# Linear attention: the rate of q from ScalarE's squares instead of VectorE's statistics

## The edit

VectorE's statistics of q, their tiles and the call are removed. ScalarE squares the two tiles of the bank and accumulates each row's sum into the column that GpSimd's common rate function reads. ScalarE does this just before it normalizes q. The buffer for the unused squares grows by two tiles of 16-bit floats.

```diff
-        stat_q = sb("stat_q", [P, NT, 6])
-        mv_q = sb("mv_q", [P, NT, 2])
-        junk_act = carve([P, 6, D], F16)
+        junk_act = carve([P, 8, D], F16)
...
             def q_rstd(b):
-                need(pool, c_qss, b + 1)
-                ch.step(pool_.tensor_tensor(sq_q[:, 1, :], mv_q[:, :, 1], eps6[:, 0:NT], ALU.add))
-                ch.wait()
-                pool_.tensor_tensor(sq_q[:, 0, :], sq_q[:, 1, :], half[:, 0:NT], ALU.pow).then_inc(c_qr, 1)
+                rstd(sq_q[:, :, :], c_qss, b + 1, c_qr)
...
-            def q_stats(b):
-                need(dve, c_q_ps, b + 1)
-                need(dve, c_qn, b)
-                for t in range(NT):
-                    ch.step(dve_.bn_stats(stat_q[:, t, :], banks[1][:, D * t:D * t + D]))
-                ch.wait()
-                for t in range(NT):
-                    last = dve_.bn_aggr(mv_q[:, t, :], stat_q[:, t, :])
-                last.then_inc(c_qss, 1)
...
-                if i + 2 < B:
-                    q_stats(i + 2)
...
+            def q_squares(b):
+                need(act, c_q_ps, b + 1)
+                for t in range(NT):
+                    last = act_.activation(junk_act[:, 6 + t, :], banks[1][:, D * t:D * t + D], ACT.Square,
+                                           accum_out=sq_q[:, 0, t:t + 1])
+                last.then_inc(c_qss, 1)
...
+                if i + 2 < B:
+                    q_squares(i + 2)
                 if i + 2 < B:
                     norm_q(i + 2)
```

## The computation

```python
def _L1_xattn_ref(q, k, v, mask, wq, wk, wv, ln_gamma, ln_beta, dense_w, dense_b):
    EPS_K = 1e-06
    EPS_LN = 1e-06
    def _layernorm(x, g, b):
        m = jnp.mean(x, axis=-1, keepdims=True)
        var = jnp.var(x, axis=-1, keepdims=True)
        return (x - m) * jax.lax.rsqrt(var + EPS_LN) * g + b
    qh = _split_heads(_layernorm(q @ wq, ln_gamma, ln_beta))
    kh = _split_heads(_layernorm(k @ wk, ln_gamma, ln_beta))
    vh = _split_heads(_layernorm(v @ wv, ln_gamma, ln_beta))
    q_prime = jax.nn.relu(qh) + EPS_K
    k_prime = (jax.nn.relu(kh) + EPS_K) * em
    kv = jnp.einsum('bhnd,bhne->bhde', k_prime, vh)
    z = 1.0 / (jnp.einsum('bhnd,bhd->bhn', q_prime, k_prime.sum(axis=-2)) + EPS_K)
    att = jnp.einsum('bhnd,bhde,bhn->bhne', q_prime, kv, z).reshape(bsz, -1, D_MODEL)
    return _layernorm(att @ dense_w + dense_b, ln_gamma, ln_beta)
```

## Where the time went without the edit

| | |
|---|---|
| time, median of 3 runs | 805.05 us (804.39, 805.05, 810.78) |
| the profiled execution's own time | 810.45 us |
| its span in the profile | 808.7 us |
| PE busy | 717.9 us (89%) |
| DVE busy | 461.1 us (57%) |
| ACT busy | 364.4 us (45%) |
| POOL busy | 371.7 us (46%) |
| mean granted TensorE clock | 0.932 |

### One profiled run, no edit

One profiled execution on the slowest core, in us unless ns is written; L12 is line 12 of the kernel. 1 busy time (PEld: TensorE's weight loads), 2 busy tenths in 40 slices (PEclk: granted clock), 3 DMA queues, 4 the chain that ended last, 5 costly groups with the idle time before them and its releaser, 6 DMA issues.

```text
span 808.7 us, 11774 instructions
## 1 busy us (share of the span) xinstructions
PE 717.9 (89%) x3864; PEld 472.2 (58%) x3864; DVE 461.1 (57%) x1310; ACT 364.4 (45%) x957; POOL 371.7 (46%) x528
## 2 busy tenths in 40 slices
PE   6989999999999999999971799998788887878987
PEld 4435555555555555555541567776677776665654
DVE  3465667675666766666532546555458784552432
ACT  2455656465565656646530346465354442110211
POOL 4555554675646657365434534543225442324040
PEclk9999999999999999999996899999999997555999
DMA  8800000000000000000001000021000000000011
GB/s 277 259 3 1 1 1 1 1 1 0 2 1 1 2 1 1 1 0 1 2 1 52 0 2 0 1 70 36 1 0 2 1 1 0 1 2 0 14 41 53
DMA packets 17709, 16.84 MB, mean 21 GB/s; under 512 B 4081, under 2 KB 16625, under 8 KB 17649
## 3 DMA queue, kind: packets, MB, share of 16 engines
q1 hardware_dynamic: 16640, 15.55, 6.1%
q10 hardware_dynamic: 1008, 0.53, 0.2%
HBM read 13.99 MB, written 2.10 MB: 20 GB/s over the span
## 4 chain that ended last, share of the span: by engine, by line
PE 70%; DVE 12%; issue 6%; POOL 6%; ACT 4%; DMA 1%; POOLq 0%; ACTq 0%; SPq 0%; DVEq 0%
PE bank L1923 17%; PE bank L1968 7%; PE bank L1991 7%; PE bank L1976 6%; PE bank L984 4%; PE bank L2000 4%; PE bank L1957 3%; PE bank L1029 2%; PE bank L1148 2%; PE bank L1016 2%; PE bank L1038 2%; PE bank L993 2%; PE bank L1006 2%; POOL arena L435 2%; PE bank L1129 2%
## 5 line engine op out<-in xcount | busy, mean ns | idle before, releaser
L1523 POOL TENSOR_SCALAR attn<-attn,recip_a 128x512 f32<-128x512 f32 x128 | 89.0, 707 | 105.5 <-DVE recip_a L1669 105.5
L1825 ACT ACTIVATE attn<-attn,negmax 128x512 f32<-128x512 f32 x128 | 91.5, 716 | 84.8 <-DVE negmax L1663 84.8
L1923 PE MATMUL bank<-arena 128*128 128x512 f32 x256 | 122.6, 609 | 1.7 <-ACT arena L1779 1.7
L1517 POOL TENSOR_TENSOR rnorm<-sumsq,half 128x8 f32<-128x8 f32 x48 | 79.0, 1648 | 42.6 <-DVE sumsq L1645 42.5
L1663 DVE CUSTOM_DVE_ANT_0 attn<-bank,mask_row 128x512 f32<-128x512 f32 x128 | 83.2, 688 | 21.1 <-PE bank L1968 18.7
L1923 PEld LDWEIGHTS bank<-arena 128*128 128x128 f32 x256 | 45.5, 192 | 56.4 <-issue 51.6
L1968 PE MATMUL bank<-arena 64*128 64x512 f32 x256 | 73.2, 649 | 2.0 <-ACT arena L1796 1.9
L1976 PE MATMUL bank<-ident,attn 128*128 128x128 f32 x512 | 68.1, 276 | 4.9 <-DVE probsT L1675 2.5
L1976 PEld LDWEIGHTS bank<-ident,attn 128*128 128x128 f32 x512 | 58.3, 142 | 23.5 <-POOL attn L1523 14.2
L350 POOL TENSOR_TENSOR arena<-arena,recip_b 128x512 f32<-128x512 f32 x32 | 33.3, 1052 | 55.9 <-DVE recip_b L487 55.9
L1650 DVE TENSOR_TENSOR arena<-bank,rnorm 128x512 f32<-128x512 f32 x48 | 33.1, 690 | 25.2 <-POOL rnorm L1517 19.3
(11 more groups left out here) (222 smaller groups left out, 1555.9 us busy)
## 6 DMA issues: line engine op xcount, KB each, us to landing
head_tab<-in_head_weights SPq DMA_DIRECT2D x1, 3072.0 KB
head_tab<-in_L_ffn_experts SPq DMA_DIRECT2D x1, 2048.0 KB, 8.5
out<-x_all SPq DMA_DIRECT2D x8, 256.0 KB, 2.1
c_all<-in_ctx SPq DMA_DIRECT2D x3, 512.0 KB, 9.3
x_all<-in_x SPq DMA_DIRECT2D x3, 512.0 KB, 9.3
arena<-in_L_xattn_Wkv SPq DMA_DIRECT2D x2, 512.0 KB, 8.7
c_all<-in_ctx SPq DMA_DIRECT2D x2, 256.0 KB, 6.4
x_all<-in_x SPq DMA_DIRECT2D x2, 256.0 KB, 7.7
```

Source lines behind the costliest of these rows:

```text
L1517: pool_.tensor_tensor(rnorm[:, i, :], sumsq[:, i, :], half[:, 0:HA], ALU.pow).then_inc(a_rn, 1)
L1523: pool_.tensor_scalar(pr, pr, recip_a[:, n, side:side + 1], 1.0, ALU.mult, ALU.mult)\
L1825: act_.activation(pr, pr, ACT.Exp, bias=negmax[:, n, side:side + 1], scale=-1.0, accum_out=rowsum[:, n, side:side + 1]).then_inc(a_ex, 1)
L1923: last = pe_.matmul(banks[bank][:, :], xT_a[:, k, P * t:P * t + P], w[:, k, :], start=k == 0, stop=k == ND - 1)
```

## On the chip

New time over old: 0.9885, so faster.

| | before | changed |
|---|---|---|
| median of 20 runs each | 807.79 us (803.97 to 810.78) | 796.53 us (793.78 to 809.02) |
| ratio, 95% interval | | 0.9885 (0.9856 to 0.9914) |
| median of a second comparison, 25 and 8 runs | 808.25 us (803.43 to 810.24) | 805.70 us (796.23 to 809.21) |
| ratio, 95% interval | | 0.9925 (0.9872 to 0.9978) |

The changed kernel is faster: by 0.0115 x 807.79 = 9.3 us in the first comparison (6.9 to 11.6 by the interval), by 6.1 us in the second (1.8 to 10.3).

The account below looks back on a forecast made before the run. The prediction took a batch loop in the linear attention, with VectorE its longest link, as the bound. Three batches at 0.5 us and three at 0.95 us gave 4.4 us, hence 800.6 us, between 796.5 and 804.5 us.

Parts of the forecast that it names:

- Where the end is set, and what a batch wins: Linear attention's batch loop: VectorE is the longest link; taking q's statistics off its queue wins up to 0.95 us a batch.
- Room on ScalarE: Linear attention: two squares and two accumulator readings take under 1.3 us, where ScalarE sat idle 4.13 us before normalizing q.
- Half of the gain lost in the early batches: Linear attention's earlier batches: ScalarE's next copy also waits for the attention's transposes, so three win 0.5 us, not 0.95.
- The first pair of statistics wins nothing: First of seven pairs in the linear attention: the rate itself is awaited, squares last about as long as statistics; no gain.
- TensorE's clock as the danger: One 12 us stretch at granted clock 0.86 lost 1.7 us; four more would cost 6.8 us, giving 807.5 us.

## Review

### Why the prediction was right, and where its sum was too small

The main cause is the length of VectorE's queue. In the linear attention VectorE is the longest link of a loop over the batches, and the statistics of q stood on it: without them a batch takes 12.75 us in place of 13.68. With the same length of idle statistics put back into VectorE's queue, while ScalarE went on making the rate, a batch took 13.67 us again, and 4.59 us were lost again of the 7.91 us by which the stretch from the last residual of the stage before to the last row norm in the loop had become shorter. With VectorE's queue left short but the rate of q held back to its old moment from the third batch on, a batch stayed at 12.75 us. The totals say less than these traces: the median was 805.67 us with the idle statistics and 798.85 us with the late rate, but 805.70 us for the changed kernel itself in the same comparison. The fastest runs were 801.76, 796.14 and 796.23 us, against 803.43 before.

That the time fell inside the forecast range is in part luck. The forecast of 800.6 us started from 805.05 us, a median of three, where 20 runs gave 807.79; it was 2.7 us too low there and took only half of the gain, and the two errors partly cancel. The measured 796.53 us stands 0.03 us above the lower end of the range, 796.5 us, the second median of 805.70 us above its upper end, 804.5 us, and no run of the changed kernel lies between 796.9 and 804.0 us. The first comparison shows a gain of 1.15%, for which the prediction gave a chance of 0.11; the second shows 0.75%, inside the 1% for which it gave 0.84.

**Where the end is set, and what a batch wins: right.** The prediction took 0.95 us a batch from the distance between the first statistic and the first of the sums behind it. Measured: 0.90 to 0.94 us in the batches that nothing else disturbed, 1.23 us in the last; idle statistics on VectorE took 0.89 to 0.95 us of each back. The other 0.31 us of the last batch have another cause, which stays open.

**Room on ScalarE: right.** The two squares and their two readings took 0.84 us (below 1.3 us was forecast), inside ScalarE's wait for the rate. That wait fell from 4.13 to 1.76 us in a batch of the middle, and no square set the end of a batch there.

**Half of the gain lost in the early batches: mis-sized.** The prediction took 0.5 us for three of the six batches, because ScalarE's next copy waits for the transposes of the attention. Only the first of the three lost that much: from the first division (594.04 us in the timeline before, 592.65 after) to the second (606.01 and 604.17) it won 0.45 us. That was not VectorE's queue: the step kept its 11.52 us with idle statistics put back and took 11.98 with the rate held back, against 11.97 before. The next two won 0.90 us and, the clock aside, 0.95. The reason for the caution was real, as ScalarE waits for those transposes now (1.25 us in the second of these two). But the chain of these two batches did not run over that copy: it ran from the sums over VectorE's output norm to GpSimd's residual and on to the keys, or over the row norm to TensorE, and there the statistics counted in full.

**The first pair of statistics wins nothing: wrong.** The argument was that the rate itself is awaited there and that squares last as long as statistics. It left out where the statistics had to stand: behind VectorE's norm of the last row of the stage before. They started 575.99 - 572.44 = 3.55 us after the last residual, the squares 574.80 - 571.90 = 2.90 us after it, as soon as q was projected. From the residual to the first division the kernel won (594.04 - 572.44) - (592.65 - 571.90) = 0.85 us, and with the 0.45 us above 1.30 us up to the second division. These 1.30 us stayed when VectorE was given its old load back (1.31 us): here it was the earlier rate that counted. Holding the rate back from the third batch on, which leaves the first pair early, cost 0.46 us of them.

**TensorE's clock as the danger: the sign was wrong.** The prediction saw 12 us at a granted clock of 0.86 and priced it at 1.7 us, then used it only as the way to a slower kernel, by more such stretches. Instead 1.66 us of the gain came from the clock: with the loop at its old length but the clock full, that batch took 13.70 us in place of 15.36. In both traces of the kernel before the clock fell to its lower level (0.50 from 627 to 630 us in the first) after TensorE had waited 2.5 us for the first row norm, and the batch took 15.36 us; in the changed kernel that wait is 1.26 us and the clock stays full. With nothing but twelve idle transposes put into that wait and the three after it in the kernel before, the batch took 13.66 us, which speaks for TensorE's idleness there as what let the clock fall. It is not shown to be the cause: this is one trace, and with idle statistics in the changed kernel the wait was 2.57 us and the clock stayed full.

Summed up: 4.4 us were forecast, all from VectorE's queue, and that queue gave 4.6 us, but by other steps: five batches at about 0.92 us and one at nothing, where the forecast had three at 0.95 us and three at 0.5 us. The linear attention gave 7.91 us: besides the 4.59 us of the queue, 1.66 us from the clock at the first row norm, 1.31 us from the earlier rate in the first batches, and 0.31 us in the last batch whose cause is open. The measured gain of the whole kernel, 9.3 us (6.9 to 11.6) in one comparison and 6.1 us (1.8 to 10.3) in another, holds it. What sets runs of the changed kernel apart lies mostly outside the linear attention: of the 13.7 us between its two traces, 9.7 us come after the loop and 5.1 us before it, in code that was not changed, less 1.0 us at its start.

### What to carry to other kernels

An engine that is busy 57% of the time can still set the pace: follow the loop that leads from one batch to the next, and count the work that stands in one engine's queue between two links of it. Whoever moves such work should also ask where its input has long been ready and only the queue kept it waiting. And where TensorE's clock dips inside a loop that waits on another engine, a shorter wait may win the dip as well, so the dip belongs into the sum as a possible gain and not only as a risk.

### What the runs showed of the hardware

A pair of squares on ScalarE, 128x256 floats from PSUM with an accumulated sum each, took 0.84 us with both readings; on VectorE a pair of statistics with both aggregates held the next operation back by 0.95 us in the loop. The Trainium skill, in "Trainium Architecture — The Big Picture", section "The five engines, in one table", lists simple arithmetic as something ScalarE is not for, since VectorE is up to about three times faster per element. No run here puts the same operation on both engines, so the traces neither confirm nor contradict this. They show that the squares on ScalarE took no longer than the statistics on VectorE, which give a mean as well, and that ScalarE had the time to spare.

The time after the loop varies between executions of the same code with TensorE's granted clock. From the last row norm in the loop to the end of the span the two traces of before took 141.1 and 134.0 us, those of the changed kernel 144.1 and 134.4; in the other three traces it took 142.2, 137.6 and 135.1 us. From 20 to 50 us after that row norm the granted clock was 0.50 in the three traces of 141 to 144 us, 0.67 in the three of 134 to 135 us, and 0.50 to 0.62 in the one of 137.6. The two traces of before between 700 and 720 us, first and second:

```profile
700.00:720.00 20.00, 15.88 (x68) 12.45 (x67) 11.07 (x39) 2.05 (x7) 5.68 (x7) 0.50 0.00 1
```

```profile
700.00:720.00 20.00, 16.28 (x77) 12.52 (x76) 11.06 (x40) 3.43 (x13) 6.78 (x11) 0.69 0.00 1
```

In the first the clock stayed at the lower of its two levels, 1.2 GHz; in the second it was at 2.4 GHz for part of the time (0.65 over the same work, which lies 4.92 us later there). This is up to 10 us, as much as the change itself gave, and why an execution goes one way or the other was not found here.
